# Attention over 39 features on eight cores: one fp32 copy of the tokens, scores and values on pieces of the array

### Which function is being tuned?

```python
B, NUM_NUM, NUM_CAT, VOCAB = (2048, 13, 26, 1250)
E, L, H = (64, 3, 2)          # F = 39 features, D = 32
def _interact(x, wq, wk, wv, wo, wres):
    b, f, e = x.shape
    Q = (x @ wq.T).reshape(b, f, H, D)
    K = (x @ wk.T).reshape(b, f, H, D)
    V = (x @ wv.T).reshape(b, f, H, D)
    scores = jnp.einsum('bqhd,bkhd->bhqk', Q, K) / jnp.sqrt(jnp.float32(D))
    attn = jax.nn.softmax(scores, axis=-1)
    out = jnp.einsum('bhqk,bkhd->bqhd', attn, V).reshape(b, f, e)
    return out @ wo.T + x @ wres.T
num_emb = num_features[:, :, None] * W_num[None] + b_num[None]
cat_emb = cat_tables[jnp.arange(NUM_CAT), cat_features]
x = jnp.concatenate([num_emb, cat_emb], axis=1)
for l in range(L):
    x = _interact(x, W_Q[l], W_K[l], W_V[l], W_O[l], W_Res[l])
logits = x.reshape(x.shape[0], -1) @ W_final.T + b_final
return jax.nn.sigmoid(logits.squeeze(-1))
```

### What was edited?

The tokens of a layer are held once, in fp32, in two buffers that take turns. The key projections and the skip are single fp32 products with block-diagonal 128x128 weights. Scores, values and worth (the last layer's values times the final weights) use the 64 rows of one sample at a time: the scores and the worth write 64 rows of PSUM for each group, so that four products of 64 rows and 39 weight columns lie on four quarters of the array, and the values use two row halves. Scores, values and worth now have the two samples of a group in two PSUM banks; worth and values share theirs, both layers' mixes share one bank, and the skip is issued directly ahead of the mix. The final logits are summed from the new layout and written with two DMAs. The core of the diff:

```diff
...
 G = 2
 TOK = J * F
-QROWS = T * F
+HALF = P // G
+QROWS = HALF + F
...
         key_w = sb("key_w", [P, L, H, T, E])
-        val_w = sb("val_w", [P, L - 1, T, H, E])
+        val_w = sb("val_w", [P, L - 1, H, E])
...
-        x_hi = [sb(f"x_hi{n}", [P, G, TOK], F32R) for n in range(L)]
-        x_lo = [sb(f"x_lo{n}", [P, G, TOK], F32R) for n in range(L)]
-        x_diag = [sb(f"x_diag{n}", [P, G, J, T, F]) for n in range(L)]
-        x_end = sb("x_end", [P, G, J, F])
+        x = [sb(f"x{n}", [P, 2, G, TOK]) for n in range(L)]
...
+        partial = sb("partial", [QROWS, T, CHUNKS, J])
+        partial_skip = sb("partial_skip", [P, G, CHUNKS, J])
+        z, size, ez, y = [sb(name, [ZROWS, G, T]) for name in ("z", "size", "ez", "y")]
+        ps_key, ps_t, ps_y, ps_x = bank("ps_key"), bank("ps_t"), bank("ps_y"), bank("ps_x")
+        ps_s = ctx.enter_context(nc.psum_tensor("ps_s", [P, T, 512], F32))
+        ps_val = ctx.enter_context(nc.psum_tensor("ps_val", [P, T, 512], F32))
...
-                    pool.wait_ge(diag_ready[last_l], c + 1)
+                    pool.wait_ge(x_ready[last_l], c + 1)
...
-                                        pattern=[[F, J]], channel_multiplier=-1)
-                for x in x_diag:
-                    last = nc.gpsimd.memset(x[:], 0.0)
-                last.then_inc(masks_made, 1)
+                                        pattern=[[F, J]], channel_multiplier=-1).then_inc(masks_made, 1)
...
-                def by_parts(out, w_parts, x_parts, stop=True):
-                    for k, (w, x) in enumerate(((0, 0), (0, 1), (1, 0))):
-                        last = nc.tensor.matmul(out, w_parts[w], x_parts[x], start=(k == 0), stop=(stop and k == 2), skip_group_check=True)
-                    return last
...
                 def project_keys(n, c):
-                    ng = groups_in(c)
                     for h in range(H):
-                        last = by_parts(ps_key[:, h * G * TOK:h * G * TOK + even(ng)], flat(key_parts, n, h), x_parts(n, ng))
+                        last = nc.tensor.matmul(ps_key[:, h * G * TOK:h * G * TOK + groups_in(c) * TOK],
+                                                key_w[:, n, h, :, :].rearrange("p t e -> p (t e)"), tokens_of(n, c),
+                                                start=True, stop=True, skip_group_check=True)
                     last.then_inc(key_done[n], 1)
                 def project_values(n, c):
                     for g in range(groups_in(c)):
-                        last = by_parts(ps_val[0:TOK, g * T * H * E:(g + 1) * T * H * E], (x_hi[n][:, g, :], x_lo[n][:, g, :]),
-                                        flat(val_parts, n))
+                        for t in range(T):
+                            half = slice(E * t, E * (t + 1))
+                            last = nc.tensor.matmul(ps_val[0:TOK, t, g * H * E:(g + 1) * H * E], x[n][half, c % 2, g, :],
+                                                    val_w[half, n, :, :].rearrange("p h e -> p (h e)"),
+                                                    start=True, stop=True, skip_group_check=True)
                     last.then_inc(val_done[n], 1)
                 def project_worth(c):
-                    ng = groups_in(c)
                     for h in range(H):
-                        last = by_parts(ps_worth[0:QROWS, h * G * TOK:h * G * TOK + even(ng)], flat(out_parts, h), x_parts(last_l, ng))
+                        for g in range(groups_in(c)):
+                            for t in range(T):
+                                half = slice(E * t, E * (t + 1))
+                                last = nc.tensor.matmul(ps_val[HALF * g:HALF * g + F, t, h * TOK:(h + 1) * TOK], out_w[half, h, :],
+                                                        x[last_l][half, c % 2, g, :], start=True, stop=True, skip_group_check=True)
                     last.then_inc(val_done[last_l], 1)
                 def turn_probs(n, c):
-                    for g in range(groups_in(c)):
+                    rows = rows_in(c)
+                    for t in range(T):
                         for h in range(H):
-                            k = (g * H + h) * P
-                            last = nc.tensor.transpose(ps_t[0:TOK, k:k + QROWS], probs[n][:, g, h, :, :].rearrange("p j k -> p (j k)"),
-                                                       ident[0:QROWS, 0:QROWS])
+                            k = (t * H + h) * P
+                            last = nc.tensor.transpose(ps_t[0:TOK, k:k + rows], probs[n][0:rows, t, h, :, :].rearrange("p j k -> p (j k)"),
+                                                       ident[0:rows, 0:rows])
                     last.then_inc(t_done[n], 1)
                 def score(n, c):
-                    for g in range(groups_in(c)):
-                        for j in range(J):
-                            k = (g * J + j) * H * F
-                            last = nc.tensor.matmul(ps_s[0:QROWS, k:k + H * F], x_diag[n][:, g, j, :, :].rearrange("p t q -> p (t q)"),
-                                                    keys[n][:, g, j, :, :].rearrange("p h k -> p (h k)"),
-                                                    start=True, stop=True, skip_group_check=True)
+                    for j in range(J):
+                        for g in range(groups_in(c)):
+                            for t in range(T):
+                                half = slice(E * t, E * (t + 1))
+                                last = nc.tensor.matmul(ps_s[HALF * g:HALF * g + F, t, j * H * F:(j + 1) * H * F],
+                                                        x[n][half, c % 2, g, j * F:(j + 1) * F],
+                                                        keys[n][half, g, j, :, :].rearrange("p h k -> p (h k)"),
+                                                        start=True, stop=True, skip_group_check=True)
                     last.then_inc(s_done[n], 1)
-                def skip_into(n, c):
-                    ng = groups_in(c)
-                    by_parts(ps_y[n][:, 0:even(ng)], flat(res_parts, n), x_parts(n, ng), stop=False)
-                def mix_values(n, c):
+                def skip_and_mix(n, c):
+                    nc.tensor.matmul(ps_y[:, 0:groups_in(c) * TOK], res_w[:, n, :, :].rearrange("p t e -> p (t e)"), tokens_of(n, c),
+                                     start=True, stop=False, skip_group_check=True)
                     for g in range(groups_in(c)):
                         for h in range(H):
                             for t in range(T):
-                                last = nc.tensor.matmul(ps_y[n][E * t:E * (t + 1), g * TOK:(g + 1) * TOK], vals[n][:, g, t, h, :],
-                                                        mix[n][:, g * H + h, :, t, :],
+                                last = nc.tensor.matmul(ps_y[E * t:E * (t + 1), g * TOK:(g + 1) * TOK], vals[n][:, t, g, h, :],
+                                                        mix[n][:, t * H + h, :, g, :],
                                                         start=False, stop=(h == H - 1), skip_group_check=True)
                     last.then_inc(y_done[n], 1)
...
-                        wait(val_ready[last_l], past3)
+                        pe.wait_ge(out_kept, 1)
+                        wait(*values_taken)
                         project_worth(past3)
-                    if this is not None:
...
+                        wait(*y_taken)
                         pe.wait_ge(val_ready[1], past2 + 1)
                         pe.wait_ge(mix_ready[1], past2 + 1)
-                        mix_values(1, past2)
-                    if this is not None:
-                        pe.wait_ge(parts_made, RES_MADE)
-                        wait(diag_ready[1], this)
-                        skip_into(0, this)
+                        skip_and_mix(1, past2)
+                        y_taken = (x_ready[2], past2 + 1)
...
-                def take_high(n, ng, x):
-                    copy(x_hi[n][:, 0:ng].rearrange("p g (j f) -> p g j f", j=J), x).then_inc(hi_ready[n], 1)
-                def take_halves(n, ng, xs):
-                    for t, x in enumerate(xs):
-                        last = copy(x_diag[n][E * t:E * (t + 1), 0:ng, :, t, :], x)
-                    last.then_inc(diag_ready[n], 1)
-                half_rows = [slice(E * t, E * (t + 1)) for t in range(T)]
-                def take_x_high(c):
+                def take_x(c):
                     ng = groups_in(c)
                     act.wait_ge(x_turned, c + 1)
-                    take_high(0, ng, tokens(ng, slice(0, P)))
-                def take_x_halves(c):
-                    ng = groups_in(c)
-                    act.wait_ge(lo_ready[0], c + 1)
-                    take_halves(0, ng, [tokens(ng, rows) for rows in half_rows])
-                def take_y_high(n, c):
-                    ng = groups_in(c)
+                    copy(x[0][:, c % 2, 0:ng].rearrange("p g (j f) -> p g j f", j=J),
```

(112 more changed lines are left out.)

162 lines of the change are left out of this document (57 added, 105 removed).

### What did one profiled run look like?

One profiled execution on the slowest core, in us unless ns is written; L12 is line 12 of the kernel. 1 busy time (PEld: TensorE's weight loads), 2 busy tenths in 40 slices (PEclk: granted clock), 3 DMA queues, 4 the chain that ended last, 5 costly groups with the idle time before them and its releaser, 6 DMA issues.

```text
span 278.8 us, 7152 instructions; the slowest of 8 cores (268.6 to 279.6 us)
## 1 busy us (share of the span) xinstructions
PE 251.7 (90%) x2655; PEld 233.0 (84%) x2655; DVE 220.5 (79%) x624; ACT 223.4 (80%) x556; POOL 154.7 (55%) x187
## 2 busy tenths in 40 slices
PE   4385999999999999999999999999999999999851
PEld 4374889998898898998988989989989999998641
DVE  6442658889888998898898988988989989889751
ACT  1325589989898998998988989989989989998730
POOL 6886447376484684764845748648558534202230
PEclk9997799999999999999999999999999999999965
DMA  3000000000000000000000000000000000000000
GB/s 72 12 14 14 10 10 9 9 12 8 6 8 9 12 9 8 11 9 6 12 8 11 7 8 9 11 9 7 12 11 6 8 6 2 4 0 4 0 0 0
DMA packets 3651, 2.66 MB, mean 10 GB/s; under 512 B 2230, under 2 KB 3490, under 8 KB 3618
## 3 DMA queue, kind: packets, MB, share of 16 engines
q0 software_dynamic: 2752, 1.73, 3.5%
q1 hardware_dynamic: 617, 0.28, 0.5%
q10 hardware_dynamic: 249, 0.20, 0.4%
HBM read 2.20 MB, written 0.00 MB: 8 GB/s over the span
## 4 chain that ended last, share of the span: by engine, by line
PE 83%; issue 5%; DVE 4%; ACT 3%; DMA 2%; POOL 1%; another core or an unknown queue 1%; POOLq 0%; DVEq 0%; ACTq 0%
PE ps_s L362 21%; PE ps_key L321 18%; PE ps_y L377 15%; PE ps_val L321 11%; PE ps_t L353 7%; PE ps_y L321 6%; PE ps_worth L321 4%; DMA tok_cat<-in_tables,row_sb 1%; PE ps_x L312 1%; POOL tok_cat L214 1%; ACT probs L603 1%; DMA cat_sb<-in_cat 1%; ACT keys L523 1%; DVE den L670 1%
## 5 line engine op out<-in xcount | busy, mean ns | idle before, releaser
L214 POOL DMA_INDIRECT tok_cat<-in_tables,row_sb x86 | 85.3, 992 | 29.7 <-issue 19.1
L252 POOL TENSOR_TENSOR gain<-probs,worth 78x468 f32<-78x468 f32 (+1 forms) x22 | 30.5, 1384 | 84.0 <-ACT worth L523 84.0
L362 PE MATMUL ps_s<-keys,x_diag 128*78 128x78 f32 x774 | 67.9, 238 | 5.1 <-issue 5.0
L362 PEld LDWEIGHTS ps_s<-keys,x_diag 128*78 128x78 f32 x774 | 62.3, 153 | 9.2 <-issue 8.9
L595 ACT ACTIVATE mix<-ps_t,same 117x312 f32<-117x312 f32 (+1 forms) x132 | 60.7, 521 | 3.9 <-PE ps_t L353 3.8
L688 DVE TENSOR_REDUCE top<-ps_s 78x6 f32<-78x234 f32 x129 | 45.4, 390 | 20.8 <-PE ps_s L362 19.1
L603 ACT ACTIVATE probs<-probs 78x468 f32<-78x468 f32 (+1 forms) x66 | 38.3, 584 | 20.9 <-DVE probs L695 14.5
L670 DVE TENSOR_REDUCE den<-probs 78x12 f32<-78x468 f32 (+1 forms) x66 | 40.9, 623 | 12.3 <-ACT probs L603 10.5
L377 PE MATMUL ps_y<-mix,vals 117*64 117x117 f32 x688 | 45.0, 272 | 0.7 <-ACT mix L595 0.5
L695 DVE TENSOR_TENSOR probs<-ps_s,top 78x234 f32<-78x234 f32 x129 | 45.0, 387 | 0.1
L321 PE MATMUL ps_key<-x_hi,key_hi 128*128 128x234 f32 (+1 forms) x132 | 42.6, 323 | 2.5 <-DVE x_lo L709 2.2
(11 more groups left out here) (105 smaller groups left out, 490.3 us busy)
## 6 DMA issues: line engine op xcount, KB each, us to landing
tok_cat<-in_tables,row_sb POOLq DMA_INDIRECT x86
key_in<-in_w_key ACTq DMA_DIRECT2D x1, 144.0 KB, 2.9
val_in<-in_w_val SPq DMA_DIRECT2D x1, 144.0 KB, 3.3
res_w<-in_wres_t SPq DMA_DIRECT2D x2, 32.0 KB
num_in<-in_num ACTq DMA_DIRECT2D x1, 52.4 KB
fin_in<-in_w_fin SPq DMA_DIRECT2D x1, 41.8 KB
cat_sb<-in_cat SPq DMA_DIRECT2D x1, 27.1 KB
fin_b<-in_b_fin ACTq DMA_DIRECT2D x1, 0.3 KB
```

The source lines that it names most:

```text
L214: pool.indirect_dma_start(out=tok_cat[:, c, n // T, n % T, :], out_offset=None, in_=tab_rows, in_offset=bass.IndirectOffsetOnAxis(ap=row_s ...
L362: last = nc.tensor.matmul(ps_s[0:QROWS, k:k + H * F], x_diag[n][:, g, j, :, :].rearrange("p t q -> p (t q)"), keys[n][:, g, j, :, :].rearr ...
```

### What were the times without the change?

| what | value |
|---|---|
| time, median of 3 | 281.16 us (280.76 to 282.45) |
| profiled execution, slowest core | 279.6 us; the span of the page 278.8 us |
| TensorE products (PE) busy | 251.7 us, 90% |
| weight loads (PEld) busy | 233.0 us, 84% |
| VectorE (DVE) busy | 220.5 us, 79% |
| ScalarE (ACT) busy | 223.4 us, 80% |
| GpSimd (POOL) busy | 154.7 us, 55% |
| chain of waits by engine | PE 83%, issue 5%, DVE 4%, ACT 3% |
| granted TensorE clock, 40 us to 260 us | 1.00 |

### What was predicted before the run?

TensorE, busy 11.02 of an 11.29 us step, was taken to set the pace; a net saving of some 0.8 us a step, 18 us over 22 steps, and 1 us of set-up gave 263 us, range 242 to 294.

### What happened to the run time?

The edit cost 7.6% of the run time.

The changed kernel takes 302.99 us (302.79 to 311.09) beside 281.35 us for the kernel before: a ratio of 1.0758 (1.0715 to 1.08). It is 7.6% slower, where 263 us was forecast. The run of 311.09 us fell in the chip's slower state, and the ratio leaves it out.

A forecast was written before the change was run, and what follows sets the result against it.

The forecast's parts named there:

- The sum of TensorE's products: TensorE's step, all product changes netted with the allowance: some 0.8 us shorter a step, 18 us in all.
- Scores: TensorE's score products, three layers: twelve products taken at 0.6 us, four abreast, instead of 0.84; saves 0.7 to 0.9 us.
- the danger that was named: Small score products not issued faster than about 0.05 us: 24 records take 1.2 us, kernel near 300; slower by over 1%: 0.25.
- Keys and skips: TensorE's three key projections (0.84 us against 0.71 each, at 1.8 ns a column) and two skips: about 0.5 us more a step.
- Values: TensorE's value products, two layers: four of 128 columns, about 0.46 us with row halves overlapping, against 0.74; 0.56 less.
- Worth: TensorE's worth product in each step: saves 0.25 us.
- the turns: TensorE's wider turns of the probabilities and more changes of array shape: an allowance of 0.3 us a step, not measured.
- The basis: The repeated step per chunk, read as 11.29 us with TensorE busy 11.02 and setting the pace.
- their copies: Six half copies, one full copy and three low parts leave each step: ScalarE to about 7.5 us, VectorE to about 8.6.
- The set-up: The part before the repeated steps: 1 us saved.

### Why was the prediction wrong?

The forecast was: the step is paced by TensorE, TensorE's products become 0.8 us shorter, 22 steps make 18 us, and the kernel ends at 263 us. It took 303.0 against 281.4. Two of its steps failed. The sum of TensorE's products came to nothing. And a step of the slowest core was taken to hold nothing but work: the delay that GpSimd's gathers (look-ups of table rows, about 1 us each to issue, four a step) cause stood in no term, and it is what made the kernel slower.

**The main cause: the gathers.** On cores 0 to 3 a gather that GpSimd issues while TensorE runs the new small score pieces makes their results come about 1.1 us late. The change puts gathers exactly there: a steady step of core 3 takes 11.87 to 11.93 us while GpSimd gathers, and 10.66 us after its last gather. On cores 4 to 7, with the same gathers at the same places, it takes 10.64 us. With the look-ups of all but the first two chunks left out, the changed kernel takes 275.0 us, and every core 271.4 to 272.3; the kernel before, treated alike, takes 270.6. The gathers thus cost 28 us after the change and 11 us before it (2 of these at the end of the kernel, on all cores), and this difference of 17 us is most of the 21.6 that were lost. Nearly half of the added loss of core 3 arises in the start, where gathers follow each other closely, the rest in the steady steps. With all gathers kept, but each made to wait until a layer's scores are done, so that it begins beside the key projection or right behind it, the changed kernel takes 282.1 us, the time of the kernel before. With only the first pair of gathers of each step moved by one score, it takes 298.9: the score that no gather meets any more is taken in time, and the hold reappears at the next one, which a gather does meet.

**Undisturbed, the step did not get shorter either.** This is the failed sum. On cores 4 to 7, where gathers hold nothing, a step takes 10.64 us against 10.68, not 0.8 less. The terms, per step:

- *Scores*, forecast to save 0.7 to 0.9 us a step in three layers, saved 1.01. Pieces of the array that overlap do what was hoped, and the danger that was named, that small records cannot be issued faster than 0.05 us, is not there: 24 records took 0.41 to 0.55 us. That its price, near 300 us, lies close to the 303.0 measured is chance.
- *Keys and skips* were forecast at +0.5 us and cost +1.10. The rate was taken from 78-column fp32 products, 1.8 ns a column. A key projection of 2 x 234 columns took 0.99 us, 2.1 ns a column, and the skip, priced by the same rate at 0.42, took 0.53 to 0.59. This term was the most mis-sized one.
- *Values* were to save 0.56 us and saved 0.17: four products of 128 columns took 0.63 to 0.65 us, not 0.46. The two row halves overlapped less than the half that was assumed: 0.16 us a product, where the mix's products of 117 columns on column halves take 0.12.
- *Worth* saved 0.12 instead of 0.25, and the turns cost 0.18 where 0.3 was allowed.

The Trainium skill, TensorEngine Tiling (Array Packing), section Instruction Overhead, gives each matmul about 60 cycles of overhead. At the full 2.4 GHz that is an estimated 0.6 us for 24 records in a row, more than the 0.41 to 0.55 measured here; counted once for each product of two records it is 0.3 us, which the measurement does not contradict.

**The basis was read on a disturbed core.** A step of 11.29 us with TensorE busy for 11.02 was taken as work. It came from core 3, and the undisturbed step of the same kernel on core 4 is 10.68. The 0.6 us between them was already the gathers' hold: with the look-ups left out, core 3 of the kernel before steps in 10.68 us too. That this kernel took 277.0 us on one die (cores 0 to 3) and 269.2 on the other, at nearly the same clock (0.975 and 0.972), stood in the same trace and was not asked about.

**What was right and brought nothing.** ScalarE and VectorE did lose their copies: 223 to 180 us and 221 to 199 us of busy time. As the forecast said, this is worth something only if TensorE becomes shorter, and it did not. The set-up did become shorter, by 0.8 us on core 4 where about 1 was forecast. It is more than given back in the tail, which the forecast did not price: on core 4, with few chunks left in flight, the last three steps grew from 9.1, 7.1 and 4.9 us to 9.3, 8.1 and 5.5, and the end after the last worth product from 9.9 to 11.4 us. There the two stores of the result take 1.83 us to issue where the one took 0.33. In the last chunk the group's columns are no longer split over two row halves: its product on GpSimd has 39 rows of 468 instead of 78 of 234, 1.16 us instead of 0.64. These parts of the tail were read from the traces and not tried alone.

**What stays open.** Why the issue of a gather holds results of TensorE, why only on cores 0 to 3, and why small pieces suffer more than a long projection. In the kernel before, whole-array scores were held by 0.3 to 0.7 us by gathers that began a little ahead of them; with the worth copied earlier in that kernel (284.2 us), gathers that began 0.4 us behind the first record did not hold them, but held turns and mixes. The attempt to give the kernel before the gathers' new moments by reordering GpSimd made GpSimd the bottleneck (288.7 us); there gathers met scores and held them by at most 0.2 us. The Trainium skill, SBUF — State Buffer, section Who interferes with whom, says that a DMA never contends with a compute engine. The traces do not contradict this for the transfers, since on core 3 the held scores were signalled before a packet of the gather moved; but its issue by GpSimd delays compute on half of the cores by 28 us in all, and by which resource the runs do not show.

### What carries over to other kernels?

Read the step on every core before summing: where two dies differed at the same clock here, the slowest core's busy time contained a wait, and the change made that wait grow while the work stayed the same. Mark the stages by an instruction whose place in the step the change does not move. Price a product from a row with its own width and type, since a rate from narrow products was 15 to 30% too low for wide ones here, and a saving on overlapped row halves cannot be inferred from column halves. When a faster engine shifts what runs beside GpSimd's gathers, place the gathers deliberately: here three waits on GpSimd moved the time by 21 us.

### What did the runs show of the hardware that was not expected?

- A gather issued by GpSimd (about 1 us) delayed the scores of the changed kernel by about 1.1 us on cores 0 to 3, and by no more than 0.14 us on core 4, with a granted clock of 1.00 on both. On core 3 the scores came before the first packet of the gather moved, and results of ScalarE and VectorE in the same time were not late. At the start, where gathers follow each other closely, the first scores of core 3 were started at 16.14 us and taken only at 22.60, on core 4 started at 16.12 and taken at 17.20.
- TensorE's own records do not show the hold; it is seen in when their semaphores were raised and in what waits for them.
- Key projections of two fp32 products that met a gather with no held work ahead of them were not held (44 of 44 on core 3 with the gathers moved); the mix's sixteen small records were, by about 0.6 us.
- Twenty-four fp32 records on four 64x64 pieces took 0.41 to 0.55 us, 17 to 23 ns each, where twelve whole-array records of the same scores took 0.84.
- A key projection as two fp32 products of 234 columns took 0.99 us, more than the six float32r products that it replaced (0.71).
